# Early half-row gathers and an interleaved first slot in a mixture-of-experts kernel on one core

## The chip, the cores and the metric

The kernel runs on one core of one Trainium2 chip. The metric is the device time of one execution in microseconds (us); lower is better. TensorE is called PE below, VectorE DVE, ScalarE ACT, GpSimd POOL and SyncE SP.

## The reference

16 sequences of 708 positions (196 image patches and 512 text tokens, width 192) go through a patch embedding, one Mamba-like block with a residual, and one mixture-of-experts feed-forward with a residual. The last of these is where the change lies:

```
route_prob = softmax(xt @ Ws + bs);  p = max(route_prob);  routes = argmax(route_prob)
h   = gelu(einsum('td,edf->tef', xt, W1) + b1)          # 9 experts, 192 -> 768
out = einsum('tef,efd->ted', h, W2) + b2                # 768 -> 192
common = out[:, 0, :];  sel = out[token, routes[token], :]
final = where(routes == 0, common * (p / p), p * sel + (1 - p) * common)
result = h_residual + final
```

So every token goes through expert 0 (`common`), and every token also goes through the expert it is routed to, if that is not expert 0.

## The kernel before

Tokens are held in 90 tiles of 128 rows, three tiles to a group, 30 groups (the last has two tiles). Three stages follow one another.

1. The block stage (until about 715 us) computes everything up to the normalised token and its routing. For each group it leaves two things in DRAM: `n_cols`, the transposed tokens, and `ffn_rows`, one row per token. A row of `ffn_rows` has ROW_W = 385 floats: 192 floats that hold the normalised token split in f16 high and low parts ("token half" below), then 192 floats of residual ("base"), then one float, the token's routing weight.
2. The stage of expert 0 (about 715 to 1026 us), function `common_step` on each engine. PE computes `first_layer` of group n in three units (20 and 10 matmuls, L1893) and `second_layer` of group n-1 (L1906 to L1908); at groups 9 to 17 it also runs `add_tiles` (L1870). ACT does the gelu (L1064) and the f16 high half (L1067), DVE the low half (L1573), the bias (L1589) and the sum (L1581). SP stores the finished base with the weight (`store_base`, L702) and the rows of `out` (`store_out`, L710), and loads columns two groups ahead (`load_cols`, L683 and L684), in one hand-written order: base and out of group n-1, then columns of group n+2, then rows. Beside this runs the routing (`route_step` on DVE): at groups 8 to 16 `mark_places` (L1506, L1508) writes one-hot marks of 10 tiles at a time; POOL multiplies them by the tile number (L883) and then a second copy in place by the row number (L885); PE sums them in `add_tiles`. At group 19 `name_rows` turns the sums into row numbers `row_ids`, at group 20 `name_places` finishes with `rt_done`.
3. The slot stage (from 1031 us). Rows are sorted by expert into 52 slots of 256 tokens. For slot n, POOL gathers two times 128 whole rows of `ffn_rows` (`gather`, L896, four slots ahead), PE transposes the token halves (L1959), DVE copies them out of PSUM (L1630, L1631), PE runs the first layer (L1951, 30 matmuls in three units) and one slot later the second (L1971 to L1973). ACT does gelu and high half (L1077, L1080), DVE the low half (L1621), the bias onto the base (L1637) and the final sum (L1644), and POOL scatters two times 128 rows to `out` (`scatter`, L904). Every engine runs the slots in order from its own queue. POOL's first gather waits for `st_base` and `st_out`, that is until every base row and every row of `out` of stage 2 is in DRAM.

The order on each engine is the program's order; `wait_ge` on semaphores ties the engines together.

Of the kernel before, what the change touches and what calls it, by code (L numbers as in the profile page):

```python
# [32 lines left out]
D = 192  # L33
DK0 = 128
DK1 = D - DK0
P = 128
# [19 lines left out]
ROW_W = 2 * D + 1  # L56
# [64 lines left out]
def build_kernel(nc, x, txt, tok_W, tok_b, W_in, conv_w, conv_b, dt_bias, A_log, D_skip, norm_w, W_out,  # L121
# [11 lines left out]
    with ctx:  # L133
# [146 lines left out]
        c_rows = [k3(co.take(GT * (D + 1)), D + 1) for _ in range(2)]  # L280
        c_g32 = [co.take(2 * GT * P).rearrange("p (a t) -> p a t", a=2) for _ in range(2)]
        c_hi, c_lo = [[co.take(FCH * GT * P // 2).bitcast(f16).rearrange("p (c t) -> p c t", c=FCH) for _ in range(2)] for _ in range(2)]
        c_w = [co.take(GT) for _ in range(2)]

        ex = Area()
        tok_row = [[ex.take(ROW_W) for _ in range(2)] for _ in range(SLOTS_AT_ONCE)]
        tok_h = [[t.bitcast(f16) for t in pair_] for pair_ in tok_row]
        fT = [ex.take(3 * SLOT // 2).bitcast(f16).rearrange("p (i t) -> p i t", i=3) for _ in range(2)]
        g32 = [ex.take(2 * SLOT) for _ in range(UNITS)]
        g_hi, g_lo = [[ex.take(FCH * SLOT // 2).bitcast(f16).rearrange("p (c t) -> p c t", c=FCH) for _ in range(2)] for _ in range(2)]  # L290
        mixed = [[ex.take(D) for _ in range(2)] for _ in range(2)]
        b2_row = [ex.take(D) for _ in range(SLOTS_AT_ONCE)]

        rt = Area(max(co.at, ex.at))
# [21 lines left out]
        row_tmp = rt.take(SL).bitcast(i32)  # L316
        out_ids = rt.take(SL).bitcast(i32)
# [111 lines left out]
        f_rows = sems("f_rows", SLOTS_AT_ONCE)  # L429
        f_bias = sems("f_bias", SLOTS_AT_ONCE)  # L430
# [56 lines left out]
        HID_BANK = (0, 1, 2, 3, 7)  # L487
# [54 lines left out]
        def slot_pipeline(step):  # L542
            for n in range(-1 - SLOTS_AHEAD, SLOTS + 2):
# [16 lines left out]
        def _(sp):  # L560
# [59 lines left out]
            def load_res(group):  # L620
                at_least(sp, st_rows[group.par], 16 * group.j)
                load_tokens(rows[group.par][:, :, D:2 * D], group, ld_res[group.par])

            def store_rows(group):
# [4 lines left out]
                sp.dma_start(ffn_rows[bass.ds(row0, GT * P), 0:2 * D].rearrange("(k p) d -> p k d", p=P), rows[group.par][:, :, 0:2 * D]).then_inc(st_rows[group.par], 16)  # L629
# [63 lines left out]
            def load_c_rows(group):  # L693
# [3 lines left out]
                sp.dma_start(rows_[:, :, 0:D], dram[:, :, D:2 * D]).then_inc(ld_rows[group.par], 16)  # L697

            def store_base(group):
                dram, rows_ = row_block(group)  # L700
                at_least(sp, base_done, GT * group.n + tiles_of(group))
                sp.dma_start(dram[:, :, D:ROW_W], rows_).then_inc(st_base[group.par], 16)  # L702
# [52 lines left out]
        def _(pool):  # L755
# [13 lines left out]
            pool.dma_start(ffn_rows[ROWS - P:ROWS, D:ROW_W], zeros[:, 0:D + 1]).then_inc(pad_zeroed, 16)  # L769
# [110 lines left out]
            for j in range(TILES // HOT):  # L880
# [3 lines left out]
                pool.wait_ge(hot_k, j + 1)  # L884
                pool.tensor_scalar(hot[:, :, 1, :], hot[:, :, 1, :], row_p1, None, ALU.mult).then_inc(hot_p, 1)  # L885
            pool.wait_ge(rt_done, 1)
            pool.wait_ge(st_base[0], 16 * (GROUPS // 2))
            pool.wait_ge(st_base[1], 16 * (GROUPS // 2))
            pool.wait_ge(st_out[0], 16 * GT * (GROUPS // 2))
            pool.wait_ge(st_out[1], 16 * (GT * (GROUPS // 2) - 1))  # L890

            def gather(t):
                at_least(pool, mix_done, 2 * (t.n - SLOTS_AT_ONCE + 1))
                for k in range(2):
# [3 lines left out]
                                            bounds_check=ROWS - 1, oob_is_err=False).then_inc(f_rows[t.r], 16)  # L898

# [17 lines left out]
        def _(act):  # L917
# [26 lines left out]
            def step(group):  # L944
# [49 lines left out]
                if valid(p3):  # L994
                    at_least(act, ln2_p, 4 * (p3.n + 1))
                    at_least(act, nlo_done, p3.n)
                    for k in range(GT):
                        last = act.activation(n32[:, k, :], rows[p3.par][:, k, D:2 * D], ACT.Identity, scale=rs2[:, k:k + 1], bias=shift2[:, k:k + 1])
# [88 lines left out]
        def _(dve):  # L1087
# [18 lines left out]
            dve.memset(ones[:, :], 1.0)  # L1106
            dve.memset(xE[DK1:E_ROWS], X_SCALE)
# [175 lines left out]
            def step(group):  # L1283
# [63 lines left out]
                if valid(pp):  # L1347
# [3 lines left out]
                    for k in range(GT):  # L1351
                        at_least(dve, o_mm, 3 * pp.n + max(k + 1, 2))
                        dve.scalar_tensor_tensor(rows[pp.par][:, k, D:2 * D], ps[:, O_BANK[k], O_COL[k]:O_COL[k] + D], rsy[:, k:k + 1],
                                                 rows[pp.par][:, k, D:2 * D], ALU.mult, ALU.add).then_inc(h2_done, 1)
                y_first(0)
                y_second(0)
                if valid(pp):
# [3 lines left out]
                    statistics(c2, st2, mv2, rows[pp.par][:, :, D:2 * D])  # L1361
# [156 lines left out]
            def name_rows():  # L1518
# [5 lines left out]
                rc.link(dve.tensor_copy(row_ids, row_f))  # L1524
                rc.link(dve.tensor_scalar(row_tmp, row_ids, TIMES - 1, None, ALU.bitwise_and))
# [86 lines left out]
            def slot_step(t):  # L1612
# [13 lines left out]
                if slot_valid(nxt):  # L1626
                    dve.wait_ge(fx_mm, nxt.n + 1)
                    at_least(dve, hid_mm, UNITS * (nxt.n - 1))
                    fx = ps[:, 4, 0:3 * SLOT // 2].bitcast(f16).rearrange("p (i t) -> p i t", i=3)
                    dve.tensor_copy(fT[nxt.par], fx)  # L1630
                    dve.tensor_copy(fE[nxt.par][0:DK1, :], fx[0:DK1, 2]).then_inc(fx_ev, 1)  # L1631
                if slot_valid(prv):
                    dve.wait_ge(f_rows[prv.r], 32 * (prv.j + 1))
                    dve.wait_ge(f_bias[prv.r], 16 * (prv.j + 1))
                    for k in range(2):
                        base = tok_row[prv.r][k][:, D:2 * D]
# [368 lines left out]
```

## Time and profile before

| | us |
|---|---|
| median of 3 runs | 1396.13 (1394.47 to 1396.33) |
| the profiled execution | 1396.44 |
| its span | 1394.5 |
| PE busy | 1284.1 (92%) |
| DVE busy | 1006.4 (72%) |
| ACT busy | 870.1 (62%) |
| POOL busy | 767.1 (55%) |

The span is the profiled time from first to last instruction; 1.9 us lie around it. Busy shares are averages over the three stages. The chain of work that ended last is 54% PE, 18% DVE, 10% issue, 7% DMA, 6% ACT and 4% POOL. In the page's line of 40 slices PE stands at 9 tenths nearly throughout the second half, with one slice at 5 near 1026 us. A matmul's duration in the timelines overlaps its successor's; the distance between starts is what it costs.

### The profile page before, as it was taken

The numbers are of one execution on the slowest core, as the hardware profiler recorded it, in microseconds if no ns is written. First come the engines' busy times: TensorE is split into PE (matmuls) and PEld (weight loads), VectorE is DVE, ScalarE is ACT, GpSimd is POOL, SyncE is SP. The second block draws the span as 40 slices with busy tenths as digits, with TensorE's granted clock in tenths as the row PEclk, the third lists the DMA queues.
The fourth block names the chain that finished last, engine by engine and source line by source line (L and its number), as shares of the span: only waits on it lengthen the run. The fifth ranks groups of instructions, "written<-read, shape, count | busy, mean of one in ns | idle before, by whom it ended". The sixth has DMA issues, their size and how long they took to land.

```text
span 1394.5 us, 34350 instructions
## 1 busy us (share of the span) xinstructions
PE 1284.1 (92%) x11284; PEld 1081.1 (78%) x11284; DVE 1006.4 (72%) x2508; ACT 870.1 (62%) x1604; POOL 767.1 (55%) x844
## 2 busy tenths in 40 slices
PE   5985899999999999999979989999959999999997
PEld 4974677777777777777757767777759999999997
DVE  2875878888888988889836779865536666656664
ACT  2322569888888888788655544455626566566554
POOL 5001567777777777777620046500036888878883
PEclk9998999999999999999979999999989999999999
DMA  8975312333444332222333434344453333334440
GB/s 203 236 201 153 97 59 86 120 117 107 118 125 124 124 108 79 70 80 77 97 102 101 115 107 120 113 124 136 130 142 84 105 104 99 101 103 110 101 85 13
DMA packets 129459, 156.11 MB, mean 112 GB/s; under 512 B 13183, under 2 KB 108809, under 8 KB 129198
## 3 DMA queue, kind: packets, MB, share of 16 engines
q1 hardware_dynamic: 116480, 123.51, 30.9%
q0 software_dynamic: 12768, 30.90, 8.4%
q8 instruction: 75, 1.23, 0.4%
q14 instruction: 56, 0.46, 0.1%
q10 hardware_dynamic: 80, 0.00, 0.0%
HBM read 99.92 MB, written 56.95 MB: 112 GB/s over the span
## 4 chain that ended last, share of the span: by engine, by line
PE 54%; DVE 18%; issue 10%; DMA 7%; ACT 6%; POOL 4%; SPq 1%; DVEq 0%; POOLq 0%; ACTq 0%
PE ps L1951 12%; PE ps L1893 8%; PE ps L1738 4%; PE ps L1972 4%; PE ps L1971 4%; PE ps L1973 4%; DMA arena<-in_L_ffn_W_dram 3%; DVE arena L1297 3%; PE ps L1760 3%; PE ps L1906 2%; DMA w_all<-in_x_dram 2%; PE ps L1907 2%; PE ps L1908 2%; PE ps L1772 2%; DVE arena L1221 2%
## 5 line engine op out<-in xcount | busy, mean ns | idle before, releaser
L896 POOL DMA_INDIRECT arena<-ffn_rows,arena x104 | 165.8, 1594 | 155.0 <-DMA out_dram<-arena 123.6
L1621 DVE SCALAR_TENSOR_TENSOR arena<-arena,g_scale 128x512 f16<-128x512 f32 x156 | 116.6, 747 | 131.5 <-ACT arena L1080 131.5
L1077 ACT ACTIVATE arena<-ps,inv_h 128x512 f32<-128x512 f32 x156 | 105.2, 674 | 147.5 <-PE ps L1951 147.5
L1951 PE MATMUL ps<-arena,w_all 128*128 128x256 f16 x1560 | 181.8, 274 | 2.6 <-DVE arena L1631 2.6
L1951 PEld LDWEIGHTS ps<-arena,w_all 128*128 x1560 | 151.6, 98 | 22.4 <-issue 3.0
L1064 ACT ACTIVATE arena<-ps,inv_h 128x768 f32<-128x768 f32 (+1 forms) x90 | 79.9, 888 | 134.6 <-PE ps L1893 134.6
L1893 PE MATMUL ps<-arena,w_all 128*128 128x384 f16 (+1 forms) x900 | 157.6, 328 | 6.3 <-DMA arena<-n_cols 3.3
L556 POOL TENSOR_TENSOR arena<-arena 128x768 f32<-128x768 f32 x60 | 130.7, 2198 | 46.5 <-DVE arena L1331 46.5
L1573 DVE SCALAR_TENSOR_TENSOR arena<-arena,g_scale 128x768 f16<-128x768 f32 (+1 forms) x90 | 93.2, 1036 | 85.6 <-ACT arena L1067 85.6
L1971 PE MATMUL ps<-w_all,arena 128*128 x624 | 153.9, 247 | 0.8 <-DVE arena L1644 0.8
L1972 PE MATMUL ps<-w_all,arena 128*128 x624 | 153.9, 247 | 0.0
L1973 PE MATMUL ps<-w_all,arena 128*128 x624 | 153.8, 247 | 0.0
L904 POOL DMA_INDIRECT out_dram<-arena x104 | 105.9, 1019 | 57.0 <-issue 33.7
L1760 PE MATMUL ps<-arena 128*128 128x64 f32 x1080 | 136.0, 277 | 0.3 <-DVE arena L556 0.3
L1906 PE MATMUL ps<-w_all,arena 128*128 128x192 f16 x534 | 132.2, 248 | 1.3 <-ACT arena L1067 0.9
L1893 PEld LDWEIGHTS ps<-arena,w_all 128*128 128x128 f16 x900 | 87.1, 98 | 59.0 <-DMA arena<-n_cols 4.2
L1760 PEld LDWEIGHTS ps<-arena 128*128 128x128 f32 x1080 | 131.5, 195 | 0.8 <-DVE arena L556 0.6
L1907 PE MATMUL ps<-w_all,arena 128*128 128x192 f16 x534 | 132.0, 247 | 0.0
L1908 PE MATMUL ps<-w_all,arena 128*128 128x192 f16 x534 | 132.0, 247 | 0.0
L1080 ACT ACTIVATE arena<-arena,g_scale 128x512 f16<-128x512 f32 x156 | 112.6, 722 | 5.1
L1297 DVE SCALAR_TENSOR_TENSOR arena<-arena,ps 128x768 f32<-128x768 f32 x120 | 111.0, 942 | 3.9 <-ACT arena L960 3.7
L859 POOL TENSOR_TENSOR arena<-arena,D_bc 128x384 f32<-128x384 f32 x90 | 73.0, 838 | 66.5 <-DVE ps L1305 65.2
(288 smaller groups left out, 3338.2 us busy)
## 6 DMA issues: line engine op xcount, KB each, us to landing
ffn_rows<-arena SPq DMA_DIRECT2D x30, 576.0 KB, 3.7
arena<-in_txt_dram SPq DMA_DIRECT2D x128, 96.0 KB
arena<-in_L_ffn_W_dram SPq DMA_DIRECT2D x18, 576.0 KB, 6.0
w_all<-in_x_dram SPq DMA_DIRECT2D x16, 588.0 KB
n_cols<-arena SPq DMA_DIRECT2D x30, 288.0 KB, 3.1
arena<-n_cols SPq DMA_DIRECT2D x30, 288.0 KB, 3.0
out_dram<-arena SPq DMA_DIRECT2D x88, 96.0 KB
ffn_rows<-arena SPq DMA_DIRECT2D x29, 289.5 KB, 2.8
```

Of the source, the lines that this page charges most:

```text
L556: return eng.tensor_tensor(M_all[:, k].rearrange("p h (n j) -> p h n j", j=TIMES), g, d, ALU.mult)
L896: pool.indirect_dma_start(tok_row[t.r][k], None, ffn_rows, bass.IndirectOffsetOnAxis(ap=row_ids[:, i:i + 1], axis=0), bounds_check=ROWS - ...
L1297: dve.scalar_tensor_tensor(dst, dst, 1.0, ps[0:n, b:b + 2, 0:384], ALU.add, ALU.mult).then_inc(silu_done, 1)
L1760: last = nc.tensor.matmul(ps[:, Y_BANK[k], h * HEADDIM:(h + 1) * HEADDIM], M_all[:, k, h, :], xs[prv.par][:, k, h * HEADDIM:(h + 1) * HEAD ...
L1893: last = nc.tensor.matmul(o, W[0:n, 0, c * P:(c + 1) * P], r, start=m == 0, stop=m == 4)
L1906: nc.tensor.matmul(o, hi, W2hi[:, 0, c, :], start=c == 0, stop=False)
L1907: nc.tensor.matmul(o, hi, W2lo[:, 0, c, :], start=False, stop=False)
L1908: last = nc.tensor.matmul(o, lo, W2hi[:, 0, c, :], start=False, stop=c == FCH - 1)
L1951: last = nc.tensor.matmul(o, W[0:n, bass.ds(e, 1), c * P:(c + 1) * P], r, start=m == 0, stop=m == 4)
L1971: nc.tensor.matmul(o, hi, wc(W2hi, c), start=c == 0, stop=False)
L1972: nc.tensor.matmul(o, lo, wc(W2hi, c), start=False, stop=False)
L1973: last = nc.tensor.matmul(o, hi, wc(W2lo, c), start=False, stop=c == FCH - 1)
```

## The change

- A row of `ffn_rows` becomes two halves of 193 floats (ROW_W = 386): the token half with one float of padding, and base with weight. The buffers `rows` in SBUF grow by 3 floats each, and DVE clears the new padding at the start (four small memsets).
- DVE computes two more lists in `name_rows` (`half_ids`, four more instructions of 8 columns): rows 2r and 2r+1 of the table seen as half rows.
- POOL no longer weights the marks by the row number. ACT does it (`weigh_rows`), after the second unit of groups 9 to 17.
- For slots 0 to 3, POOL gathers the token halves right after `rt_done` (8 gathers), before it waits for the stores of stage 2; behind that wait it gathers the base halves of these slots (8 gathers), then goes on with whole rows from slot 4. DVE waits for the base halves (`f_base`) only at the bias of each of these slots.
- PE transposes slot 0 ahead of group 29 of stage 2, and runs units 0 and 1 of slot 0 before the last second layers (of group 29); unit 2 comes after them. DVE and ACT are reordered to match, PSUM banks are rotated, and the slot stage's buffers are laid over parts of stage 2's that are free by then.

```diff
-ROW_W = 2 * D + 1
+HALF_W = D + 1
+ROW_W = 2 * HALF_W
...
-        HID_BANK = (0, 1, 2, 3, 7)
+        HID_BANK = (0, 7, 1, 2, 3)
...
+        COMMON_LAST = GROUPS - 1
...
-            pipeline(eng, common, 0, C_LOOP0, C_LOOP1, GROUPS + 1)
+            pipeline(eng, common, 0, C_LOOP0, C_LOOP1, COMMON_LAST)
...
+        def fx_bank(t):
+            return 1 if t.n == 0 else 4
...
-                pool.wait_ge(hot_k, j + 1)
-                pool.tensor_scalar(hot[:, :, 1, :], hot[:, :, 1, :], row_p1, None, ALU.mult).then_inc(hot_p, 1)
             pool.wait_ge(rt_done, 1)
-            pool.wait_ge(st_base[0], 16 * (GROUPS // 2))
-            pool.wait_ge(st_base[1], 16 * (GROUPS // 2))
-            pool.wait_ge(st_out[0], 16 * GT * (GROUPS // 2))
-            pool.wait_ge(st_out[1], 16 * (GT * (GROUPS // 2) - 1))
+
+            half_rows = ffn_rows.rearrange("r (h w) -> (r h) w", h=2)
+
+            def fetch(t, h, done):
+                for k in range(2):
+                    i = 2 * t.n + k
+                    pool.indirect_dma_start(tok_row[t.r][k][:, h * HALF_W:(h + 1) * HALF_W], None, half_rows,
+                                            bass.IndirectOffsetOnAxis(ap=half_ids[h][:, i:i + 1], axis=0),
+                                            bounds_check=2 * ROWS - 1, oob_is_err=False).then_inc(done, 16)
...
+            for n in range(SLOTS_AHEAD):
+                fetch(Group(0, n, SLOTS_AT_ONCE), 0, f_rows[n])
+            pool.wait_ge(st_base[0], 16 * (GROUPS // 2))
+            pool.wait_ge(st_base[1], 16 * (GROUPS // 2))
+            pool.wait_ge(st_out[0], 16 * GT * (GROUPS // 2))
+            pool.wait_ge(st_out[1], 16 * (GT * (GROUPS // 2) - 1))
+            for n in range(SLOTS_AHEAD):
+                fetch(Group(0, n, SLOTS_AT_ONCE), 1, f_base[n])
...
+            def weigh_rows(j):
+
+                hot = at_i[j % 2][:, :, 1, :]
+                act.wait_ge(rt_g, 6)
+                act.wait_ge(hot_k, j + 1)
+                act.activation(hot, hot, ACT.Identity, scale=row_p1).then_inc(hot_p, 1)
...
+                        if i == 1 and isinstance(group.n, int) and 9 <= group.n < 9 + TILES // HOT:
+                            weigh_rows(group.n - 9)
...
             drain_and_common(act, step, common_step)
+            common_step(Group(COMMON_LAST // 2, COMMON_LAST % 2))
...
+                        if u == 0:
+                            act.wait_ge(c_lo_done, GT * GROUPS)
...
+                rc.link(dve.tensor_scalar(half_f, row_f[:, 0:2 * SLOTS_AHEAD], 2.0, None, ALU.mult))
+                rc.link(dve.tensor_copy(half_ids[0], half_f))
+                rc.link(dve.tensor_scalar(half_f, half_f, 1.0, None, ALU.add))
+                rc.link(dve.tensor_copy(half_ids[1], half_f))
...
                     dve.wait_ge(f_rows[prv.r], 32 * (prv.j + 1))
+                    if prv.n < SLOTS_AHEAD:
+                        dve.wait_ge(f_base[prv.n], 32)
...
+            slot_step(Group(-1, SLOTS_AT_ONCE - 1, SLOTS_AT_ONCE))
+            common_step(Group(COMMON_LAST // 2, COMMON_LAST % 2))
+            common_step(Group(GROUPS // 2, GROUPS % 2))
             slot_pipeline(slot_step)
...
-            pipeline(pe, common_step, 1, C_LOOP0, C_LOOP1, GROUPS + 1)
+            pipeline(pe, common_step, 1, C_LOOP0, C_LOOP1, COMMON_LAST)
             pe.wait_ge(rt_done, 1)
             pe.wait_ge(e_ready, 1)
...
+                    if t.n == 0 and i == 1:
+                        pe.wait_ge(c_gelu, GT * GROUPS)
+                    if t.n == 1 and i == 0:
+                        pe.wait_ge(base_done, GT * GROUPS - 1)
...
+                hidden(t, (2,) if t.n == 0 else (0, 1, 2))
+                turn_rows(t.shift(1))
+                result(t.shift(-1))
+
+            first_slot = Group(0, 0, SLOTS_AT_ONCE)
+            turn_rows(first_slot)
+            common_step(Group(COMMON_LAST // 2, COMMON_LAST % 2))
+            hidden(first_slot, (0, 1))
+            common_step(Group(GROUPS // 2, GROUPS % 2))
```

## Rows read from the trace of the kernel before

**Rows 1.** Busy time by stretch: us, then PE, PEld, DVE, ACT, POOL, clock, DMA.

```profile
1026.00:1040.00 14.00, 1.10 (x10) 0.64 (x7) 1.08 (x3) 0.00 (x0) 6.96 (x7) 0.65 0.57 130
...
1080.00:1380.00 300.00, 300.00 (x3270) 282.54 (x3268) 187.20 (x408) 181.08 (x272) 234.15 (x176) 1.00 0.38 96
```

**Rows 2.** The chain that ended last, across the handover: start, us, what.

```profile
1022.30 0.88 issue
...
1031.21 0.32 POOL arena L896
...
1032.71 5.66 DMA arena<-ffn_rows,arena
```

**Rows 3.** Timeline of PE, first slots: start, us, what, idle before and releaser.

```profile
1038.50 0.80 PE L1959 MATMUL ps<-ident_h,arena 128*128 128x128 f16 x6 [12.20 <-DMA arena<-ffn_rows,arena]
1040.23 5.20 PE L1951 MATMUL ps<-arena,w_all 128*128 128x256 f16 x30 [0.93 <-DVE arena L1631]
...
1047.39 3.47 PE L1951 MATMUL ps<-arena,w_all 128*128 128x256 f16 x30 [1.63 <-DVE arena L1631]
...
1063.91 0.50 PE L1959 MATMUL ps<-ident_h,arena 128*128 128x128 f16 x6
```

**Rows 4.** Timeline of PE, stage 2, groups with marks and the one after.

```profile
807.84 3.44 PE L1893 MATMUL ps<-arena,w_all 128*128 128x384 f16 x20 [0.96 <-DMA arena<-n_cols]
...
818.49 1.88 PE L1870 MATMUL ps<-arena 128*128 128x208 bf16 x10 [2.38 <-POOL arena L885]
...
822.52 3.43 PE L1893 MATMUL ps<-arena,w_all 128*128 128x384 f16 x20
...
832.79 3.43 PE L1893 MATMUL ps<-arena,w_all 128*128 128x384 f16 x20
...
910.13 3.43 PE L1893 MATMUL ps<-arena,w_all 128*128 128x384 f16 x20
```

**Rows 5.** Timelines of POOL and ACT, stage 2, and ACT's cast of 1152 columns.

```profile
834.75 3.10 POOL L883 TENSOR_TENSOR arena<-arena 128x1040 bf16<-128x1040 bf16 x1 [7.82 <-DVE arena L1506]
...
840.86 0.90 ACT L1064 ACTIVATE arena<-ps,inv_h 128x768 f32<-128x768 f32 x1 [2.61 <-PE ps L1893]
...
301.65 1.24 ACT L1049 ACTIVATE w_all<-arena,scale 128x1152 f16<-128x1152 f32 x1
```

**Rows 6.** Timelines of SP, DVE and PE around late column loads.

```profile
815.68 0.50 SPq L684 DMA_DIRECT2D arena<-n_cols  x1
...
839.32 0.50 SPq L684 DMA_DIRECT2D arena<-n_cols  x1
...
932.66 0.22 DVE L1528 CAST arena<-arena 128x104 f32<-128x104 int32 x1
...
936.25 0.50 SPq L684 DMA_DIRECT2D arena<-n_cols  x1
...
939.51 3.44 PE L1893 MATMUL ps<-arena,w_all 128*128 128x384 f16 x20 [0.97 <-DMA arena<-n_cols]
```

**Rows 7.** Timeline of POOL: a gather of the first burst, then the steady state.

```profile
1045.98 1.48 POOL L896 DMA_INDIRECT arena<-ffn_rows,arena  x1 [0.30 <-issue]
...
1079.22 2.33 POOL L896 DMA_INDIRECT arena<-ffn_rows,arena  x1 [0.30 <-issue]
1081.85 1.02 POOL L904 DMA_INDIRECT out_dram<-arena  x1 [0.30 <-issue]
```

**Rows 8.** Timeline of DVE beside the long gather of Rows 7.

```profile
1079.26 0.73 DVE L1637 SCALAR_TENSOR_TENSOR arena<-arena 128x192 f32<-128x192 f32 x2
1079.91 0.74 DVE L1621 SCALAR_TENSOR_TENSOR arena<-arena,g_scale 128x512 f16<-128x512 f32 x1
1080.57 0.73 DVE L1644 SCALAR_TENSOR_TENSOR arena<-ps,arena 128x192 f32<-128x192 f32 x2
```

**Rows 9.** The gathers' line L896 by itself: time from issue to landing.

```profile
DMA to landing us min/median/max: 3.1/4.6/7.1
```

**Rows 10.** The sum onto the residual in `rows`, line L1353: ns min/median/max.

```profile
L1353 DVE SCALAR_TENSOR_TENSOR arena<-ps,arena x90: 382/409/420, 173.3 to 711.0; 128x192 f32<-128x192 f32 x90
```

More of the change, by code:

```diff
@@ L316, in build_kernel @@
         row_tmp = rt.take(SL).bitcast(i32)
+        half_f = rt.take(2 * SLOTS_AHEAD)
+        half_ids = [rt.take(2 * SLOTS_AHEAD).bitcast(i32) for _ in range(2)]
         out_ids = rt.take(SL).bitcast(i32)
@@ L542, in slot_pipeline @@
         def slot_pipeline(step):
-            for n in range(-1 - SLOTS_AHEAD, SLOTS + 2):
+            for n in range(0, SLOTS + 2):
                 step(Group(n // SLOTS_AT_ONCE, n % SLOTS_AT_ONCE, SLOTS_AT_ONCE))
@@ L997, in step @@
                     for k in range(GT):
-                        last = act.activation(n32[:, k, :], rows[p3.par][:, k, D:2 * D], ACT.Identity, scale=rs2[:, k:k + 1], bias=shift2[:, k:k + 1])
+                        last = act.activation(n32[:, k, :], rows[p3.par][:, k, HALF_W:HALF_W + D], ACT.Identity, scale=rs2[:, k:k + 1], bias=shift2[:, k:k + 1])
                     last.then_inc(n32_done, 1)
@@ L1106, in _ @@
             dve.memset(ones[:, :], 1.0)
+            for r in range(2):
+                dve.memset(rows[r][:, :, D:HALF_W], 0.0)
+                dve.memset(rows[r][:, :, ROW_W - 1:ROW_W], 0.0)
             dve.memset(xE[DK1:E_ROWS], X_SCALE)
@@ new lines, in hidden @@
+            def hidden(t, units):
+                if not slot_valid(t):
+                    return
+                if units[0] == 0:
+                    expert_of[t.par] = load_expert(t)
+                    pe.wait_ge(fx_ev, t.n + 1)
+                e = expert_of[t.par]
+                T, E = fT[t.par], fE[t.par][0:E_ROWS, :]
+                for i in units:
+                    at_least(pe, gelu_done, UNITS * t.n + i + 1 - len(HID_BANK))
+                    if t.n == 0 and i == 1:
+                        pe.wait_ge(c_gelu, GT * GROUPS)
+                    if t.n == 1 and i == 0:
+                        pe.wait_ge(base_done, GT * GROUPS - 1)
+                    for a in range(2):
+                        c = 2 * i + a
+                        o = ps[:, hid_bank(t, i), a * SLOT:(a + 1) * SLOT]
+                        for m, (W, n, r) in enumerate(((W1A, P, T[:, 0]), (W1A, P, T[:, 1]), (W1B, P, T[:, 0]), (W1D, P, T[:, 2]), (W1E, E_ROWS, E))):
+                            last = nc.tensor.matmul(o, W[0:n, bass.ds(e, 1), c * P:(c + 1) * P], r, start=m == 0, stop=m == 4)
+                    last.then_inc(hid_mm, 1)
@@ new lines, in turn_rows @@
+            def turn_rows(t):
+                if not slot_valid(t):
+                    return
+                pe.wait_ge(f_rows[t.r], 32 * (t.j + 1))
+                at_least(pe, fx_ev, t.n)
+                fx = ps[:, fx_bank(t), 0:3 * SLOT // 2].bitcast(f16)
+                for k in range(2):
+                    for i, col in enumerate((0, D + DK1, DK0)):
+                        last = nc.tensor.transpose(fx[:, i * SLOT + k * P:i * SLOT + (k + 1) * P], tok_h[t.r][k][:, col:col + P], ident_h[:, :])
+                last.then_inc(fx_mm, 1)
@@ new lines, in result @@
+            def result(t):
+                if not slot_valid(t):
+                    return
+                ep = expert_of[t.par]
+                at_least(pe, hi_done, UNITS * (t.n + 1))
+                at_least(pe, lo_done, UNITS * (t.n + 1))
+                at_least(pe, mix_done, 2 * t.n)
+                wc = lambda W, c: W[:, bass.ds(ep, 1), c, :]
+                for c in range(FCH):
+                    for k in range(2):
+                        hi, lo = [g[t.par][:, c, k * P:(k + 1) * P] for g in (g_hi, g_lo)]
+                        o = ps[:, 5 + k, 0:D]
+                        nc.tensor.matmul(o, hi, wc(W2hi, c), start=c == 0, stop=False)
+                        nc.tensor.matmul(o, lo, wc(W2hi, c), start=False, stop=False)
+                        last = nc.tensor.matmul(o, hi, wc(W2lo, c), start=False, stop=c == FCH - 1)
+                        if c == FCH - 1:
+                            last.then_inc(two_mm, 1)
```

86 lines of the change are left out of this document (31 added, 55 removed).

## The prediction

> **What bounds the kernel now.** I read the stretches first, then the chain over the handover from expert 0 to the slots, then PE's own timeline, looking only for places where PE stands still. In the slot stage PE is busy 300.00 us of 300 at full clock, while POOL has 234 [rows 1]: one slot is 72 PE instructions (30 + 6 + 36), and 3270 of them in 300 us make a round of 6.61 us. Stage 2 is PE's too, apart from short stops. So time can be had only where PE is idle, and there are two such places.
>
> First, the handover. In the 14 us from 1026 PE works 1.10 us and the mean granted clock is 0.65 [rows 1]. The chain shows why: last sum on DVE, stores of base and out, first gather on POOL at 1031.21, second issued at 1032.71, 5.66 us until it lands, then the transposes [rows 2], before which PE sat idle 12.20 us [rows 3]. Then slot 0's first layer takes 5.20 us where slot 1's takes 3.47, and both waited for DVE's copy, 0.93 and 1.63 us [rows 3].
>
> Second, the marks. PE waits for POOL's L885 before `add_tiles`, the first time 2.38 us [rows 4]. A mark group without such a wait lasts 832.79 - 822.52 = 10.27 us; the nine from 807.84 to 910.13 last 102.29 [rows 4]. Nine times 10.27 is 92.4, so 9.9 us are lost there. The first alone takes 14.68, 4.41 too many, of which 2.38 are the wait; I read most of the other 2.0 as PE running slower after it, since the ten mark matmuls take 1.88 us.
>
> **The marks, part by part.** POOL's 3.10 us multiply stays [rows 5]; its second one goes to ACT. ACT's nearest row is 1.24 us for 1152 columns; for 1040 I estimate 1.2. ACT has 2.61 us idle before the third unit's gelu in these groups [rows 5], and this is just where the weighing is put: 1.4 us of cover remain, and above 2.6 us per weighing the excess would be PE's. Its operand is ready: in the group that starts at 832.79 L883 ends at 837.85, and ACT would be weighing until about 839.5, against PE asking at 840.8, when the third unit's matmuls end and release the gelu [rows 5]. Queued behind the weighing on ACT is only that gelu. So the waits go.
>
> What is late next? The column loads. DVE's marks at L1506 and L1508 delay the last sum of a group, that delays `store_base` on SP, and the loads stand behind it on that queue. The row for the lateness is 936.25: issue of L684, and PE starts at 939.51, 3.26 us later, having waited 0.97 [rows 6]. In the first mark group L684 is issued at 815.68, 7.84 us after that group began [rows 6, 4]; plus 3.26 is 11.1, more than 10.27. So 0.8 us of wait comes back once. In the group from 832.79 it is issued at 839.32, 6.53 us in, so 9.8 against 10.27: 0.5 us of margin in each of the other eight [rows 6]. Gain of the marks: 9.9 - 0.8 = 9.0 us (between 5, if half a microsecond of jitter shows in every group, and 9.9).
>
> **The half lists.** Four chained instructions more in `name_rows`. One link there takes 0.22 us, and this chain is what made the load at 936.25 late [rows 6]. I take the same for 8 columns as for 104: 0.9 us, all of it on PE's wait at 939.51 (bounds 0 and 1.0).
>
> **The early gathers.** Eight on POOL, 1.0 us plus 0.30 between them, about 10.5 us from some 935 on, in a stretch where POOL is idle; they have 70 us to land. They move 0.8 MB beside SP's column loads, whose margin is small. I take 0.5 us (0 to 1.5, a load late once or twice).
>
> **The handover.** PE now does, ahead of the last second layers, the transposes (0.50) and 20 matmuls of slot 0 (20/30 of 3.47 = 2.3), and 0.88 us of waiting there [rows 2] is swallowed. So the last sum of stage 2, and with it POOL's release, come 1.9 us later: 1031.21 becomes 1033.1. The cover for this is complete: PE no longer depends on POOL at that point, as slots 0 to 3 have their tokens.
>
> Now PE, in this trace's times. Last second layers end 1028.2, unit 2 of slot 0 and transposes of slot 1 at 1029.8, then DVE's two low halves and the copy stand in the way as they did at 1047.39; first layer of slot 1 from about 1031.2, second of slot 0 from 1034.8, slot 2 from 1037.8, second layer of slot 1 wanted at 1041.4. The bias of slot 0 is ahead of the last low half of slot 1 on DVE, and now waits for `f_base`: everything behind it on DVE waits too, and PE's second layer of slot 1 after that. Before, the first pair was in 7.3 us after POOL's release (1031.21 to 1038.50); so it is in by 1040.4, and DVE needs 2 us more for bias, low half and sum: 1042.4. One microsecond of PE wait, perhaps none, for half rows carry half the bytes.
>
> The narrower place is slot 4, the first with whole rows. Its gathers stand behind eight half gathers, each about as dear for POOL as a whole one: second one issued at 1033.1 + 9 x 1.305 = 1044.9, plus up to 2.3 us if DVE holds POOL up (next paragraph), plus 4.6 (median) to 5.7 until landed [rows 9, 2]: 1049.5 to 1052.9. PE wants it at about 1048. I take 1051. Before, this transpose began at 1063.91 [rows 3]. From there on both kernels run 6.61 us per slot, so the gain is the difference: 12.9, say 13.0 us (11.0 to 14.4). In it lie the 12.2 us gap, the slow first layer and the copy's wait, less 3 us of wait at slot 4. Such a wait may lower the clock as the 2.38 us one did, where 1.63 at 1047.39 did not; I subtract 1.0 (0 to 2.0).
>
> **DVE against POOL.** A gather usually takes 1.0 us, but 2.33 when it starts beside L1637 and L1621 and ends after L1644 [rows 7, 8]; in the first burst one took 1.48 [rows 7]. In the new order DVE catches up from 1040.4 on, with some nine instructions in a row, just as POOL issues the last half gathers and those of slot 4. If only the kind of L1637 and L1621 holds POOL, that is 0.7 to 0.9 us for each of three gathers, 2.3 us. The Trainium skill (SBUF — State Buffer, section "SBUF: two separate sides") says that a DVE instruction with two SBUF inputs and a GpSimd one that reads SBUF exclude each other, and warns that DMAs whose descriptors GpSimd writes starve while DVE holds the shared port. By that rule the long gather of rows 7 and 8 is such a block, which fits, and it speaks against putting eight more gathers there; it is rival 1.
>
> **Without effect, by my reading.** The rows grow from 385 to 386 floats, which shifts the starts of `rows` and later buffers. L1353 saw odd and even starts before and stayed within 382 to 420 ns [rows 10]; 90 times the spread is 3.4 us either way, most of it beside PE. I take 0. The memsets at the start (four) run while pixels load. Slot 0's transposes before group 29 need 0.8 us of DVE, which waits there anyway.
>
> **Sum.** 9.0 - 0.9 - 0.5 + 13.0 - 1.0 = 19.6 us. The span 1394.5 becomes 1374.9, the profiled 1396.44 becomes 1376.8; the median of the runs shown lies 0.3 lower, at 1396.13, so 1376.5.
>
> **Rivals.**
> 1. DVE's catching up holds POOL as a whole, 1040.9 to 1046.8 (to the run's end and 0.2), and one more gather after it: slot 4 lands at 1057, the handover gives 7 instead of 13, the clock costs its full 2.0. 9.0 - 1.4 + 7.0 - 2.0 = 12.6: 1383.5. For it: the 2.33 us gather ended only 0.2 us after DVE's run. Against: in the first burst, with slots 0 and 1 on DVE, no gather took over 1.48 [rows 7]. Chance 0.17.
> 2. The marks' waits come back as waits for columns, since margins are 0.5 us and SP's queue is in order: marks give 4 instead of 9: 1381.5. For it: four such waits exist before. Against: the loads' timing hardly varies. Chance 0.13.
> 3. Slower. POOL runs its four indirect DMAs per round without a pause: 2.33 + 3 x 1.02 + 4 x 0.30 = 6.6, PE's round [rows 7]. In the new kernel it starts some 6 us behind PE. If its new phase lets DVE catch two of the four, a round takes 6.61 + 1.3 = 7.9; over 44 slots that is 57, less the 5 us of lead that the gathers have, against 19.6: 1429. It decides from a round of 6.61 + 25/44 = 7.2 us on. Against: only the one beside the pair L1637 and L1621 is long, the next takes 1.02 [rows 7, 8]. Chance 0.05.
> 4. The change does less than it says: PE does not get past slot 1 before the base halves because of some order on DVE. Then 12.9 falls to about 8, 1381.5 as rival 2. Chance 0.05.
>
> **Chances.** The forecast has 0.58, within 1373 to 1380. 0.2%, 2.8 us, is about what a measurement of this kernel tells from no change. Faster by more: the forecast and rivals 1, 2 and 4, 0.58 + 0.17 + 0.13 + 0.05 = 0.93; slower 0.05; the last 0.02, same, for costs not seen that eat all. The range takes in the first two rivals, and below all good ends (9.9, 14.4, no cost): 1372, less 2 of the row width's spread: 1370 to 1384.
>
> **What would show it.** Right: no wait of PE's L1870; a weighing on ACT of about 1.2 us, nine times; POOL's L885 gone; 0.8 us wait for `n_cols` after the first mark group and 1.8 us where 0.97 was; the gap of 12.20 gone, PE above 85% from 1026 to 1040, the first base gather near 1024, 1033.1 less what the marks give; a PE wait of 2 to 3 us at slot 4's transposes; rounds of 6.61 after it. Wrong: a DVE wait for base halves beyond 8 us after POOL's release, rounds above 6.7, or column waits in most mark groups.

## The result and the profile after

The changed kernel takes 1382.65 us (median of four runs, 1376.26 to 1385.01) against 1396.23 for the kernel before on the same chip: a ratio of 0.990, 95% interval 0.9879 to 0.9921. That is 13.6 us faster (by the interval, 11.0 to 16.9), where 19.6 were forecast; the time lies inside the range, 6.1 us above the forecast, and the shortfall is clear of the noise. The execution that was profiled is the fastest of the four (1376.26, span 1374.4), so its trace flatters the change; a second one (e1, span 1378.2) stands beside it.

The same stretches as ahead of the prediction, in the kernel after; the columns are those of [rows 1]:

```profile
1016.00:1030.00 14.00, 12.48 (x133) 11.20 (x132) 8.28 (x17) 9.14 (x14) 7.28 (x8) 1.00 0.46 109
...
1070.00:1360.00 290.00, 289.20 (x3153) 272.17 (x3151) 181.97 (x396) 174.76 (x263) 228.86 (x172) 1.00 0.35 95
```

Where [rows 1] had 1.10 us of PE work in 14 at a granted clock of 0.65, there are 12.48 at 1.00. The slot stage is full in both, but for 0.8 us. PE's timeline, from the marks to slot 4; it answers to [rows 3] and [rows 4]:

```profile
802.41 3.44 PE L1950 MATMUL ps<-arena,w_all 128*128 128x384 f16 x20 [0.84 <-DMA arena<-n_cols]
...
812.27 0.26 PE L1963 MATMUL ps<-w_all,arena 128*128 128x192 f16 x1 [0.56 <-DVE arena L1633]
...
813.76 3.43 PE L1950 MATMUL ps<-arena,w_all 128*128 128x384 f16 x20
...
896.57 3.43 PE L1950 MATMUL ps<-arena,w_all 128*128 128x384 f16 x20
...
926.78 3.44 PE L1950 MATMUL ps<-arena,w_all 128*128 128x384 f16 x20 [0.98 <-DMA arena<-n_cols]
...
1018.25 3.49 PE L2014 MATMUL ps<-arena,w_all 128*128 128x256 f16 x30 [1.15 <-DVE arena L1683]
...
1036.45 0.51 PE L2025 MATMUL ps<-ident_h,arena 128*128 128x128 f16 x6 [0.94 <-DMA arena<-ffn_rows,arena]
...
1044.44 0.25 PE L2040 MATMUL ps<-w_all,arena 128*128 x1 [0.87 <-DVE arena L1698]
```

The 12.20 us gap is gone, and the largest wait of the handover is 1.15 us (line 2014 is the old 1951, 2025 the old 1959, 1633 the old 1581). PE waits for POOL in none of the nine mark groups any more. So far all is as it should be; the end is not. POOL's drain, the last thing that the program does, first in the kernel before and then in the one after (duration in ns three times, then start):

```profile
L133 POOLq DRAIN  x1: 4631/4631/4631, 1389.4 to 1389.4; - x1
```

```profile
L134 POOLq DRAIN  x1: 10834/10834/10834, 1363.4 to 1363.4; - x1
...
L134 SPq DRAIN  x1: 13/13/13, 1366.7 to 1366.7; - x1
...
L134 SPq EVENT_SEMAPHORE  x1: 17/17/17, 1374.4 to 1374.4; - x1
```

In both kernels SP is past its last wait, and so the outputs are written (1392.7 and 1366.7); before, 1.8 us remain from there, after, 7.7, in which only POOL's drain is under way and no DMA moves anything.

Between landmarks of PE's timeline the span splits as follows (us; the gain is before minus after; stage 2 begins with the first matmuls of line 1893, now 1950; "group 29" is its first 20 matmuls of 256 columns, "slot 4" and "slot 51" are their transposes; slot 0's transposes, 0.33 us, now stand ahead of "group 29" and so fall into the row before it):

| stretch | before | after | gain | e1 | gain | forecast |
|---|---|---|---|---|---|---|
| start to stage 2 | 712.07 | 706.94 | 5.1 | 709.0 | 3.1 | 0 |
| to the first mark group | 95.77 | 95.47 | 0.3 | 95.83 | -0.1 | 0 |
| nine mark groups | 102.29 | 94.16 | 8.1 | 94.95 | 7.3 | 9.0 |
| to group 29 | 104.25 | 106.01 | -1.8 | 106.8 | -2.6 | -1.4 |
| group 29 to slot 4 | 49.53 | 33.87 | 15.7 | 34.69 | 14.8 | 12.0 |
| slot 4 to slot 51 | 310.44 | 311.87 | -1.4 | 310.8 | -0.4 | 0 |
| slot 51 to the end | 20.15 | 26.08 | -5.9 | 26.1 | -5.9 | 0 |

The first row is no part of the change: over the kernels below, with and without it, stage 2 began anywhere from 707 to 715.7 us. Without it the two traces gain 15.0 and 13.2 us, and the median 13.6.

### The profile page after: what moved, and what is told of

It is laid out like the page before. It is cut to its first block, busy times and chain, and to the rows that moved or that the text cites. A ratio compares the mean times of both kernels' runs of the same rounds, so it can differ in the third digit from the quotient of the medians.

```text
span 1374.4 us, 34385 instructions
## 1 busy us (share of the span) xinstructions
PE 1277.7 (93%) x11284; PEld 1077.8 (78%) x11284; DVE 1000.9 (73%) x2516; ACT 879.9 (64%) x1613; POOL 744.9 (54%) x843
## 3 DMA queue, kind: packets, MB, share of 16 engines
q8 instruction: 75, 1.23, 0.4%
## 4 chain that ended last, share of the span: by engine, by line
PE 54%; DVE 18%; issue 10%; DMA 7%; ACT 6%; SPq 2%; POOL 2%; DVEq 0%; POOLq 0%; ACTq 0%
PE ps L2014 11%; PE ps L1950 8%; PE ps L1795 4%; PE ps L2040 4%; PE ps L2042 4%; PE ps L2041 4%; PE ps L1817 3%; DMA w_all<-in_x_dram 3%; DVE arena L1345 3%; PE ps L1963 2%; PE ps L1965 2%; PE ps L1964 2%; PE ps L1829 2%; DMA arena<-in_L_ffn_W_dram 2%; PE ps L1799 2%
## 5 line engine op out<-in xcount | busy, mean ns | idle before, releaser
L920 POOL DMA_INDIRECT arena<-ffn_rows,arena x96 | 157.5, 1640 | 29.3 <-issue 29.0
L2014 PEld LDWEIGHTS ps<-arena,w_all 128*128 x1560 | 150.8, 97 | 20.2 <-issue 1.3
```

What stands on the lines that cost most here:

```text
L920: pool.indirect_dma_start(tok_row[t.r][k], None, ffn_rows, bass.IndirectOffsetOnAxis(ap=row_ids[:, i:i + 1], axis=0), bounds_check=ROWS - ...
L2014: last = nc.tensor.matmul(o, W[0:n, bass.ds(e, 1), c * P:(c + 1) * P], r, start=m == 0, stop=m == 4)
```

## The experiments

**e1, the kernel after again**, unchanged, to see what of its first trace repeats.

> The changed kernel unaltered, to see where its executions differ from each other. In its first trace the last slot's transposes began 26.0 us earlier than before, but the span shrank by 20.1 only: POOL's drain at the end of the program took 10.83 us instead of 4.63. Theory A: the drain is a property of this kernel, so a second trace shows about 10 us again, and the times scatter by what happens at the start and in the block stage. Theory B: the drain varies from run to run (4 to 16 us) and is what spreads the times over 9 us; then this trace shows another drain, and span minus drain is within 2 us of the first one's 1363.6.

1382.79 us against 1396.66: 0.9898 (0.9881 to 0.9915). The table has its stretches. The drain is 10.839 us. The 5 us at the start do not repeat in full, the drain's 6 do.

**e2, the marks alone**: the kernel before with the weighing on ACT and nothing else.

```diff
-                pool.wait_ge(hot_k, j + 1)
-                pool.tensor_scalar(hot[:, :, 1, :], hot[:, :, 1, :], row_p1, None, ALU.mult).then_inc(hot_p, 1)
...
+                        if i == 1 and isinstance(group.n, int) and 9 <= group.n < 9 + TILES // HOT:
+                            weigh_rows(group.n - 9)
```

> The kernel before, with only the weighing of the marks moved from POOL to ACT. Theory: nine mark groups take 94 us instead of 102.3 (the changed kernel's 94.16, with a column wait of about 0.8 after the first), ACT's weighing about 1.2 us each, nothing else moves: 8 us faster, 1388. Rival (the gain comes back as waits for columns or later in the stage): 1392 or more. POOL's drain at the end stays near 4.6 us, as nothing of the gathers is touched.

1389.9 us (1388.29 to 1394.95, seven runs), 0.9957 (0.9941 to 0.9973): 6 us (3.8 to 8.2), where 8 were expected. In its trace the nine mark groups take 94.84 us, 7.5 less than before. The drain stays at 4.634 us, so it does not come from the marks.

**e3, everything but the marks**: the kernel after with the weighing back on POOL, the same lines the other way round.

> The changed kernel with the weighing back on POOL. Theory: the marks' 8 us are lost and nothing else, so 8 us slower than the changed kernel, 6 to 8 faster than before (half lists and gathers -2, slots reached 17 to 18 earlier, drain +6 if that is the early gathers' doing). Rival: the two parts interact, since with 8 us less between rt_done and the end the early gathers collide with more; then it lies 5 or less above the changed kernel.

1388.44 us, 0.9934 (0.9918 to 0.995). PE waits for POOL's weighing again, 6.9 us in five times, the longest 2.4. With e2 the two parts add up: 0.0043 and 0.0066 of the time make 0.0109, and the whole change has 0.0102. The marks are worth 6 us, the rest, with the drain in it, 9.

**e4, no interleaving**: PE takes the first two units of slot 0 after the last second layers, not between them.

```diff
             common_step(Group(COMMON_LAST // 2, COMMON_LAST % 2))
-            hidden(first_slot, (0, 1))
             common_step(Group(GROUPS // 2, GROUPS % 2))
+            hidden(first_slot, (0, 1))
```

> The changed kernel with one part undone on PE: units 0 and 1 of slot 0 run after the last second layers of expert 0's stage instead of ahead of them (transposes stay where they are, as do the early gathers). Theory: slot 4's whole rows are the narrow place, and POOL is released 1.9 us earlier by this order, so slot 4 lands earlier; PE pays the 0.9 us wait for the last low half and 2.3 us less are pulled ahead. Net within 1 us of the changed kernel, slightly to either side. Rival: the interleaving carries the gain, this kernel is 2.3 us or more slower than the changed one.

1383.29 us, 0.9896 (0.9879 to 0.9913), the same as after. From group 29 to slot 4 it takes 35.62 us against 33.87 and 34.69. PE waits 0.88 us before the last second layers and 1.86 us before slot 1's first layer, which takes 5.13 us instead of 3.49, at a granted clock of 0.68 from 1027.65 to 1033; in exchange POOL is released 16.9 us after group 29 begins, not 18.0, and PE meets no wait at slot 4. So the interleaving by itself is worth between nothing (by the time) and 1.7 us (by the traces). How the halves fare without their early place is e11.

**e5, the eight early gathers twice**, the second set behind the first. If the drain counts DMAs, or the early gathers load POOL or the queues in stage 2, this shows it.

```diff
                 fetch(Group(0, n, SLOTS_AT_ONCE), 0, f_rows[n])
+            for n in range(SLOTS_AHEAD):
+                pool.wait_ge(f_rows[n], 32)
+                fetch(Group(0, n, SLOTS_AT_ONCE), 0, f_rows[n])
```

> The changed kernel with the eight early gathers of token halves issued twice, the second time to the same place; POOL is otherwise idle there, so nothing but POOL's queue and some DMA traffic should notice. Indirect DMAs 224 instead of 216. POOL's drain at the end was 4.63 us in both kernels with 208 of them and 10.83 to 10.84 us in all four with 216. Theory (the drain grows with the number of indirect DMAs, 0.78 us each): 17 us here, span up by 6 plus at most 2. Rival (it depends on something else in the changed kernel, such as its second kind of gather): 10.8 us again, span up by 0 to 2.

1382.4 us (1382.27 to 1383.62), 0.9912 (0.9895 to 0.9928), drain 10.842 us. Eight gathers more cost nothing that the time shows, though in its trace the stretch to group 29 is the longest of all, 107.44 us, with a wait of 0.98 us for columns at 962.41. The drain does not grow with them.

**e6 and e7, two slots and six slots in halves** in place of four. For both a constant `SPLIT` takes the place of `SLOTS_AHEAD` in the lists, the semaphores `f_base` and the loops over `fetch`; what is not split is gathered whole (in e7, `slot_step` leaves out the whole gathers of slots 4 and 5).

```diff
+SPLIT = 2
...
-            for n in range(SLOTS_AHEAD):
+            for n in range(SPLIT):
                 fetch(Group(0, n, SLOTS_AT_ONCE), 1, f_base[n])
+            for n in range(SPLIT, SLOTS_AHEAD):
+                gather(Group(0, n, SLOTS_AT_ONCE))
```

> The changed kernel with only slots 0 and 1 split in halves; slots 2 and 3 are gathered whole behind the four base halves. 212 indirect DMAs. Theory of the count: drain 7.7 us. For the handover: slot 2's second gather is issued 5 x 1.3 us after POOL's release and lands 4.6 us later, 11 us after it, where the changed kernel wants slot 2 at 7.6 us after its first base gather (1028.18 against 1020.57): slot 2's transposes 3 to 4 us later than in the changed kernel, slots 4 on without a further wait, so 2 to 3 us lost there against the 1.7 lost at slot 4 before, and 3 won at the end: same time within 1.5 us. Rival: the drain stays at 10.8 and it is 1 to 3 us slower.

> The changed kernel with six slots split instead of four (220 indirect DMAs). Slot 4 no longer waits: its step from slot 3's transposes falls from 8.27 to 6.61 us. POOL gathers whole rows first for slot 6, about 15.7 us after its release, in time. Its scatters start as late as before, so DVE's 3.6 us wait for a landed scatter stays or not by the landing alone. Theory of the count: drain 13.9 us, 3.1 more, so 1 to 2 us slower in all although the slots are reached 1.7 earlier. Rival (no count): 1.5 to 2.5 us faster than the changed kernel.

Two: 1391.52 us, 0.9963 (0.9947 to 0.9979); PE runs dry at slot 2's transposes, 10.1 us in one wait for whole rows, where a delay of 3 to 4 was expected. They begin 11.2 us after POOL's release, as expected; but the 1028.18 that the expectation took for the time at which PE wants slot 2 belongs to slot 3, and in the changed kernel slot 2's transposes stand at 1021.57, 6.6 us sooner. Six: 1379.12 us (1377.8 to 1381.5), 0.9887 (0.9867 to 0.9906); the step from slot 3 to slot 4 takes 7.06 us, where the change has 8.27 and e1 9.10. How far the halves reach decides the handover: two fall short by ten microseconds, four by about two, six by half a one. Beyond four little is won: from slot 5 to slot 6 the kernel with six takes 8.02 us (7.66 after, 6.62 in e1), so from slot 3 to slot 6 it is 0.9 and 0.7 us faster than they are, and by the ratios (0.9887 against 0.990 and 0.9898) the intervals overlap.

**e8, columns first**: SP issues the column loads ahead of the stores of `out`.

```diff
                     store_base(prv)
-                    store_out(prv)
                 if group.n >= 0 and valid(group.shift(2)):
                     load_cols(group.shift(2))
+                if valid(prv):
+                    store_out(prv)
```

> The changed kernel with SP's queue reordered in expert 0's stage: the column loads stand ahead of the stores of out (three DMAs, 1.93 us) instead of behind them. Theory: PE's waits for columns (3.2 us in 5 and 5.7 in 7 in the two traces of the changed kernel) come from SP's queue and vanish, 3 to 5 us faster, 1378 to 1380. Rival: rows of out then land later and free their buffer later, so DVE's bias waits instead, no gain.

1378.59 us (1376.87 to 1379.97), 0.9878 (0.9861 to 0.9894). PE waits for no column load at all (3.2 us in five times after, 5.7 in seven in e1); in their place PE's line 1964 waits for DVE, 4.7 us in seven times, where it waited 1.6 and 1.4. Both waits together are 4.8 us after, 7.2 in e1 and 4.7 here. It is 4 us faster than the change by the medians, but these come from different sets of runs; by the ratios, each against the kernel before of its own set, it is 0.9878 against 0.990 and 0.9898, 3 us with intervals that overlap. So a gain is likely, but not shown.

**e9, the row's width alone**: the kernel before with rows of 386 floats.

```diff
-ROW_W = 2 * D + 1
+ROW_W = 2 * D + 2
```

> The kernel before with rows of 386 floats instead of 385 and nothing else (a padding float at the end of each row, cleared once, stored with the token half). POOL's drain at the end: 4.63 us in both kernels with rows of 385; with rows of 386 it was 11.17, 10.84 and 10.51 us for 100, 96 and 92 whole-row gathers, and eight more half-row gathers changed nothing. So the count of DMAs is out, and it looks like 0.08 us for each whole row gather. Theory W (the row's width): drain about 11.5 us here with 104 whole gathers, so 6 to 7 us slower than before. Theory H (the half-row gathers' being there at all): drain 4.6 us and no change in time. Both: the block stage does not notice the width.

1395.38 us, 0.9995 (0.9982 to 1.0008), drain 4.631. The width costs nothing that the time or the drain shows.

**e10, six slots and columns first**, e7 and e8 together.

> The changed kernel with both helpful edits, six split slots and the column loads ahead of the stores of out. If they add up (3.5 and 4.1 us below the changed kernel's median in their own runs): 1375 to 1376. If they buy the same wait: 1378.

1378.54 us (1374.38 to 1379.94), 0.9874 (0.9853 to 0.9896), the lowest ratio of all, but its interval overlaps those of e7 and e8: the two gains do not add up as expected. Drain 10.509.

**e11, the half gathers late**: all sixteen stand behind POOL's wait for the stores, and PE and DVE take slot 0 in the old order. The form of the gathers stays, their early place goes.

```diff
-            for n in range(SLOTS_AHEAD):
-                fetch(Group(0, n, SLOTS_AT_ONCE), 0, f_rows[n])
             pool.wait_ge(st_base[0], 16 * (GROUPS // 2))
...
             for n in range(SLOTS_AHEAD):
+                fetch(Group(0, n, SLOTS_AT_ONCE), 0, f_rows[n])
+            for n in range(SLOTS_AHEAD):
                 fetch(Group(0, n, SLOTS_AT_ONCE), 1, f_base[n])
```

> The changed kernel with all sixteen half-row gathers behind the wait for stage 2's stores, and PE and DVE therefore in the old order (transposes of slot 0 after the last second layers); rows, half lists and marks as in the changed kernel. Handover: the first transposes wait again for a gather after POOL's release, about 10 us of PE idle, slot 0 runs its first layer at about 5 us, slot 4's transposes come 14 to 15 us later than in the changed kernel (1051 against 1036.45 in its first trace). POOL's drain at the end: theory F (the half-row form of the gather) 10.84 us, so 14 to 15 us slower than the changed kernel, 1397; theory E (their being issued early, with POOL's long wait behind them) 4.6 us, so only 8 to 9 slower, 1391.

1395.19 us, 0.9998 (0.9983 to 1.0013). PE's timeline of it, and POOL's drain:

```profile
1026.69 0.82 PE L2025 MATMUL ps<-ident_h,arena 128*128 128x128 f16 x6 [11.78 <-DMA arena<-ffn_rows,arena]
1028.44 5.42 PE L2014 MATMUL ps<-arena,w_all 128*128 128x256 f16 x30 [0.93 <-DVE arena L1683]
```

```profile
L134 POOLq DRAIN  x1: 10846/10846/10846, 1378.2 to 1378.2; - x1
```

The gap and the slow first layer of [rows 3] are back, 11.78 and 5.42 us. The marks are still gained (94.69 us for the nine groups, 7.6 less than before) and the drain still costs 6.2, which with 0.7 for the half lists makes about zero. So the early place of the gathers, with the order on PE and DVE that it allows, is the whole gain of the handover, and it is not the early place that costs at the end.

**e12, one gather of half rows**: the kernel of e9 and a single such gather, of rows that nothing reads, issued by POOL ahead of slot 4's own gathers (not behind them, as the expectation has it) and overwritten by slot 5's. POOL also waits for its landing (a semaphore `probe`) ahead of slot 5's gathers.

```diff
+                if isinstance(t.n, int) and t.n == 4:
+                    pool.indirect_dma_start(tok_row[5][0][:, 0:ROW_W // 2], None, ffn_rows.rearrange("r (h w) -> (r h) w", h=2),
+                                            bass.IndirectOffsetOnAxis(ap=row_ids[:, 0:1], axis=0),
+                                            bounds_check=2 * ROWS - 1, oob_is_err=False).then_inc(probe, 16)
```

> The kernel before with rows of 386 floats (which cost nothing, 0.9995), and one indirect gather of half rows more: 128 half rows through the view of the rows in halves, into the tile of slot 5, issued by POOL between the gathers of slots 4 and 5, and overwritten by slot 5's own gather. Nothing reads what it brings. Theory H1: the presence of gathers of half rows lengthens POOL's drain at the program's end, and one is enough. Then the drain takes 10.5 to 11.8 us where the kernel before has 4.63, and the time is about 6.5 us above it plus 0 to 1.3 for the instruction: 1402 to 1404 where the kernel before has 1396. Rival H2: it takes many of them, or one early ones' place in POOL's order: the drain stays at 4.6 us, and the time within 1396 to 1398.

1402.57 us (1401.39 to 1405.33) against 1396.11, 1.0045 (1.0028 to 1.0062): 6.5 us slower (3.9 to 8.7) by one added instruction of about a microsecond. POOL's timeline and its drain:

```profile
1044.80 1.00 POOL L896 DMA_INDIRECT arena<-ffn_rows,arena  x1 [0.30 <-issue]
1046.11 1.00 POOL L903 DMA_INDIRECT arena<-ffn_rows,arena  x1 [0.31 <-issue]
```

```profile
L133 POOLq DRAIN  x1: 10531/10531/10531, 1392.1 to 1392.1; - x1
```

The last stretch, from slot 51's transposes to the end, is 26.1 us against 20.2 in e9, so the drain explains 5.9 of them. All drains beside what POOL issued:

| kernel | indirect DMAs in all | of these, gathers of half rows | indirect DMAs after the last half-row gather | drain, us |
|---|---|---|---|---|
| before, e2, e9 | 208 | 0 | - | 4.63 |
| e12 | 209 | 1 | 200 | 10.53 |
| e6 | 212 | 8 | 204 | 11.17 |
| after, e1, e3, e4, e8, e11 | 216 | 16 | 200 | 10.83 to 10.85 |
| e7, e10 | 220 | 24 | 196 | 10.51 |
| e5 | 224 | 24 | 200 | 10.84 |

One gather of half rows more is enough, and neither the number of such gathers nor their time of issue matters. The differences of 0.3 us among the long drains follow no column: e12 and the changed kernel both have 200 in the fourth, and are 0.3 us apart. One rival stands: every kernel with gathers of half rows also issues more than the 208 indirect DMAs of the others, e12 with 209 included. Whether the form does it (its shorter rows, the view of twice as many rows, the larger bound) or an indirect DMA beyond the 208th, of whatever form, no run separates; the kernel before with one gather of whole rows more would have.

## Why the prediction was right, and where not

**What bounds the kernel, and the two places**: right. The gap of 12.20 us and the waits for POOL's weighing are gone, and e3 and e11 bring each back by undoing its part.

**The marks**: forecast 9.0, measured 8.1 and 7.3 in the traces of the change, 7.5 in that of e2 and 6 by the times of e2, inside 5 to 9.9. The cover held: the weighing takes 1.15 us nine times (1.2 forecast), and nobody waits for it. ACT's timeline in the third mark group, against [rows 5]:

```profile
829.40 1.15 ACT L1092 ACTIVATE arena<-arena 128x1040 bf16<-128x1040 bf16 x1
832.10 0.90 ACT L1104 ACTIVATE arena<-ps,inv_h 128x768 f32<-128x768 f32 x1 [1.56 <-DVE arena L1625]
```

1.56 us of the 2.61 us of idle time are left. What comes late next was in part another than forecast. The 0.8 us of wait for columns after the first mark group did not come: PE starts the next group at 813.76 with no wait. The first mark group still takes 11.35 us against 10.27, 1.1 too many, and here PE waits for DVE's sum (line 1633), 0.56 us at 812.27 and 0.16 at 807.50, while DVE is busy 10.95 of the 11.35 us, all at a granted clock of 1.00. So of the 2.0 us that the prediction put mostly to PE running slower, about half was not that, though the clock in the kernel before was 0.58 from 818.49 to 822.52. The margin of 0.5 us for columns in the other eight failed once in the first trace (0.28 us of wait at 876.02, the group before it 10.71 long) and twice in e1, once with 0.91: rival 2 at a fraction of its size. With the loads ahead of the stores (e8) the column waits vanish and waits for DVE take most of their place.

**Half lists and early gathers**: forecast 0.9 and 0.5, measured 1.8 together (2.6 in e1). The other runs take this apart. e11 has the half lists and no early gather, and its stretch to group 29 is 104.98 us, where before has 104.25: the half lists cost 0.7. Of the rest, 0.33 us are slot 0's transposes, which the forecast counts in the handover, and 0.7 (1.5 in e1) are left for the early gathers, within the 0 to 1.5 given. The wait, though, is not where it was expected: the one that stood at 939.51 stayed at 0.98 in place of 1.8, and the lists' cost comes in the group before it, which takes 11.50 us against 10.67 and has 0.45 us of wait for DVE's line 1633.

**The handover**: forecast 13.0 less 1.0 for the clock, measured 15.7 and 14.8, less the 0.33 us of transposes that fall into the row before; that is a little beyond the end of 14.4 in the first trace and at it in e1. POOL's timeline:

```profile
1020.57 1.00 POOL L912 DMA_INDIRECT arena<-ffn_rows,arena  x1 [79.32 <-DMA out_dram<-arena]
...
1029.69 1.29 POOL L912 DMA_INDIRECT arena<-ffn_rows,arena  x1 [0.31 <-issue]
1031.29 1.67 POOL L920 DMA_INDIRECT arena<-ffn_rows,arena  x1 [0.30 <-issue]
1033.27 1.00 POOL L920 DMA_INDIRECT arena<-ffn_rows,arena  x1 [0.30 <-issue]
```

POOL's release comes 17.99 us after group 29 begins, where before it was 16.83: 1.2 later, forecast 1.9, so 0.7 better, of which 0.33 are those transposes. Slot 4's second gather is issued 12.70 us after the release; nine starts at 1.305 make 11.7, so DVE held POOL for 0.96 us where the prediction took 0 to 2.3. PE starts the transposes 3.18 us after that issue, where it had put 4.6 to 5.7. So slot 4 begins 15.9 us after the release and not 17.9, 2.0 better. 12.9 + 0.7 + 2.0 = 15.6, the 15.7 of the trace. The term for landing was mis-sized: the median of all gathers, 4.6 us, stood for one that landed in 3.1 (3.3 in e1), the short end of [rows 9]. Why this one lands so soon is not shown.

The clock did not fall: PE waited 0.94 us at slot 4 (1.10 in e1), not 2 to 3, and the granted clock was 1.00 from 1028.18 to 1043.07, so the 1.0 for it was not due. e4 shows what the term was for: behind its wait of 1.86 us the clock was 0.68.

**Rounds after slot 4**: rival 3 did not come. The rounds keep 6.61 us; POOL's long gather beside DVE's pair is there as before (2.38 us at 1046.01), one of four. But "from there on both kernels run 6.61 us per slot" missed a wait. DVE's second sum of slot 2 needs the buffer of slot 0's scatter, and this scatter stands behind the gathers:

```profile
1037.18 1.03 POOL L937 DMA_INDIRECT out_dram<-arena  x1 [0.30 <-issue]
1038.51 1.43 POOL L937 DMA_INDIRECT out_dram<-arena  x1 [0.30 <-issue]
```

```profile
1043.76 0.42 DVE L1698 SCALAR_TENSOR_TENSOR arena<-ps,arena 128x192 f32<-128x192 f32 x1 [3.62 <-DMA out_dram<-arena]
```

DVE waits 3.62 us until it has landed, and the step from slot 5 to slot 6 takes 7.66 us, a microsecond more than a round, with 0.87 us of wait for this sum at 1044.44. In e1 DVE waits 2.12 us there and no step grows; but there PE waits 1.04 us for slot 0's sum at 1033.73, since DVE gets slot 0's base halves 6.8 us after POOL's release (6.2 in the first trace), and this is part of the 9.10 us ahead of slot 4. The prediction has that wait, one microsecond or none. The twelve indirect DMAs in a row ahead of that scatter were counted for the gathers they bring, not for the scatter that they put back.

**The end**: this is the step that failed. The sum has no term behind slot 4: it takes over the last 20 us as they were. They are 5.9 us longer here, and 5.6 to 6.5 in every trace with half-row gathers, and 19.6 less 5.9 is 13.7, the 13.6 of the medians. The forecast time is off by 6.1, so this missing term has the size of the whole miss. That the rest fits so well is luck: the handover gave 3.7 and 2.8 us more than its net 12.0, the marks 0.9 and 1.7 less than their 9.0, and the slots and the stretch to group 29 fell short by 0.4 to 1.4 each. No row of the kernel before shows a gather of half rows, or a 209th indirect DMA. The added gathers were costed at their issue and their bytes, not at what they leave for the end.

**Rival 1**, DVE holding POOL as a whole, fell: of the four gathers issued beside DVE's catching up (1026.73 to 1032.8) two took longer, 1.29 and 1.67 us (in e1 1.23 and 2.35). The gather of 2.38 us beside DVE's pair is still there. The Trainium skill (SBUF — State Buffer, section "SBUF: two separate sides") has a DVE instruction with two SBUF inputs and a GpSimd one that reads SBUF exclude each other; that gather agrees with it, though no run here tells this cause from another. A gather beside such instructions lost 0.3 to 1.4 us here, two of the four in the first trace lost nothing, and POOL went on with the next at once. **Rival 4** fell as well: PE passes slots 0 to 3 with no wait above 1.15 us.

## What to carry to other kernels

A wait for the whole of something, where its consumer first needs only the part that is long ready, is worth splitting, and the split has to reach until the unsplit stream has caught up: count the issues ahead of the first whole one (with two slots split the whole change gains 5 us, with four 14, and with six no more that the intervals tell apart). When a change brings DMAs that the kernel did not have, read the last 20 us of the span as well, down to the drains; one added gather cost 6.5 us in all, 5.9 of them there. On a queue that works in order, loads that PE waits for may belong ahead of stores that nobody waits for: here that removed every wait for columns, but waits for DVE took their place, and the 3 us by the ratios are not clear of the noise.

## What the runs showed of the hardware

POOL's drain at the program's end depends on a gather issued 200 indirect DMAs earlier: 4.63 us in the three kernels with 208 indirect DMAs, all of whole rows, and 10.51 to 11.17 us in the eleven traces that have at least one gather of half rows through a view of twice as many rows, and so at least 209 indirect DMAs. Which of the two it is stays open. Repeated gathers into idle time of POOL cost nothing that the time showed (e5), and a half-row gather costs POOL the same 1.00 us of issue and 0.30 behind it as one of whole rows, with half the bytes.
